# Layer-1 attention behind a mixture of experts: key placement, weight loads and engine orders moved

## The chip, the cores and the metric

The program runs on all 8 cores of one Trainium2 chip. No core waits for another; each computes the shared layers whole or in its own part. The metric is the time of one execution in microseconds, that of the slowest core. Cores 0 to 3 are one die, 4 to 7 the other. Engines: TensorE (PE), VectorE (DVE), ScalarE (ACT), GpSimd (POOL), and SyncE (SP), which here only issues DMAs.

## The reference

Four decoder layers over 8 x 256 rows of width 128. Each has an attention over a context of 64 rows per batch and then a feed-forward part. What the change touches is the second half of layer 0 and the first of layer 1:

```python
def _L0_ffn_ref(x, gate_w, gate_b, w1, b1, w2, b2):   # E = 8, F = 512, TOP_K = 2
    flat = x.reshape(-1, D)
    logits = flat @ gate_w + gate_b
    topv, topi = lax.top_k(logits, TOP_K)
    topw = jax.nn.softmax(topv.astype(jnp.float32), axis=-1).astype(x.dtype)
    routing = jnp.zeros_like(logits).at[jnp.arange(T)[:, None], topi].set(topw)
    def body(acc, params):
        W1e, b1e, W2e, b2e, we = params
        h = jax.nn.gelu(flat @ W1e + b1e, approximate=False)
        out = h @ W2e + b2e
        return (acc + out * we[:, None], None)

def _L1_xattn_ref(query, key, value, attn_mask, Wq, bq, Wk, bk, Wv, bv, Wo, bo):   # H = 16, head size 8
    q, k, v = ...
    scores = jnp.einsum('nhsd,nhtd->nhst', q, k) / np.sqrt(D).astype(np.float32)
    scores = jnp.where(attn_mask == 0, jnp.float32(-jnp.inf), scores)
    attn = jax.nn.softmax(scores, axis=-1)
    out = jnp.einsum('nhst,nhtd->nhsd', attn, v)
    return out @ Wo.T + bo
```

Each is applied to a normalised x and added to it. Layer 1's feed-forward part is a product-key memory, layers 2 and 3 are another attention and another mixture of experts each.

## The kernel before

**The stage.** The function `experts_and_attention` (L1533) holds both halves in one block with one instruction stream per engine; the order in each stream is the order in which the code is written, and semaphores alone tie the streams together.

**The experts** (`TileFFN`, L885). The 2048 rows, twice each, are sorted by expert into 39 tiles of 128 rows. For each tile GpSimd gathers the rows with an indirect DMA (L943) into a ring of 4; TensorE transposes them (L951), multiplies up (L960), transposes the hidden tile (L969) and multiplies down (L981, L982); ScalarE rounds (L1016, L1028) and takes the gelu (L1022); VectorE takes the rests of the roundings (L1044, L1048) and adds the halves of the output (L1055, L1057); SP stores the output rows y to DRAM (L1074), from a ring of 4 as well: L1055 of tile n waits for the store of n - 4.

**What is done meanwhile.** Behind its gather of tile n GpSimd calls `place(n)`: a memset at n = 4, at 5 to 12 the eight placements of the keys (L1220; one head pair's keys kept and the others zeroed, 128 x 512 each), at 13 to 16 the four adds of the bias rows (`BiasRows.add`, L1146). VectorE calls `place_values(n)` at 8 to 11 (L1235). SP issues the four loads of the next attention's weights (`load_attention_weights`, L1513) behind store 24: 512 KB each, 2 MB in all. The six expert weights of layer 2 (`load_expert_weights`, L1523; 1 MB each) are issued once all 16 tiles of the attention are combined.

**The attention** (`NarrowAttention`, L1149), 16 query tiles of 128 rows, all keys of a batch at once. GpSimd fetches the two expert outputs of each row by indirect DMAs (`fetch`, L1244) into a ring of 4, takes the root of the variance (`root`, L1253 to L1255) and adds the output bias (`bias_x`, L1260). VectorE combines (`add_first` L1278, `add_second` L1284, `take_stats` L1289, `aggregate` L1293), takes the maximum of the scores (`reduce`, L1303), subtracts it (`shift`, L1309), inverts the sums (`invert`, L1314), scales (`scale`, L1320) and adds the output product to x (`add_out`, L1327). ScalarE normalises (L1373), stores the transposed x (L1380) and q (L1386), takes the exponential (L1391) and stores the transposed probabilities (`store_p`, L1397). TensorE transposes x (`turn_x`, L1427), makes q (`make_q`, L1431), the scores (`scores`, L1442 and L1444), transposes the probabilities (`turn`, L1453), and multiplies values (`values`, L1463 and L1467) and output (`output`, L1476); `products` (L1100) are 16 small products for the next stage.

**PSUM.** Scores take banks 0 to 3, the transposed probabilities 4 and 5. Bank 6 (PV) holds the value product and the sums, bank 7 (LINE) the output product, the transposed x and q; so `turn_x` waits until q has been stored and until the output product has been added:

```python
        if self.q_made:
            pe.wait_ge(self.q_stored, self.q_made)
        if self.outputs:
            pe.wait_ge(self.out_added, self.outputs)
```

**Lags.** In its round t VectorE reduces t, combines t + 5, inverts t - 3 and adds the output of t - 4; TensorE makes the scores of t + 2, turns x of t + 4, turns the probabilities of t, multiplies the values of t - 1 and the output of t - 2. `keep_busy` (L469) issues matmuls of the identity that nobody reads.

## Time and profile before

| | us |
|---|---|
| median of 3 runs (lowest, highest) | 534.06 (531.83, 534.85) |
| the profiled execution | 536.34 |
| its span, slowest core (core 2) | 534.6 |
| spans of the 8 cores | 525.4 to 534.6 |
| PE busy / PEld busy | 425.7 (80%) / 349.5 (65%) |
| DVE busy | 356.9 (67%) |
| ACT busy / POOL busy | 236.5 (44%) / 219.7 (41%) |

The span runs from the first to the last instruction of the slowest core, and the execution's own time is 1.7 us longer. PE is matmuls, PEld weight loads, which overlap them. Shares of busy time are averages over the whole program; the stage of this case lies at about 106 to 319 us of core 2: expert tiles to 204, attention behind. The granted clock is a share of the full 2.4 GHz. A source line's busy time does not tell who limits a stage; the starts of one line that comes once a tile do, and the idle time written in brackets behind an instruction with what ended it. "issue" stands for time in which the engine waited for nothing that the profile shows, "remote" for a release that it cannot place.

### The profile page before, as it was taken

To read this page: it belongs to the slowest core of one execution; us is meant where nothing else is said; L and a number is where in the kernel's file an instruction comes from. 1 tells how busy PE (TensorE), PEld (TensorE's weight loads), DVE (VectorE), ACT (ScalarE), POOL (GpSimd) and SP (SyncE) were. 2 spreads that over 40 slices of the span, in tenths; PEclk is the share of its full clock that TensorE was granted. 3 is DMA by queue.
4 is the path that set the end of the run, shared out by engine and by line. 5 is a ranking of instruction groups with operands and counts; after the bars stand their busy time and mean duration, and the time that the engine had idled before them with its cause. 6 is when DMAs were issued, how large, how long until landed. Compare 5 with 4: busy or idle time off the path is not lost. (4 is left out here: it accounts for less than half of the span.)

```text
span 534.6 us, 8843 instructions; the slowest of 8 cores (525.4 to 534.6 us)
## 1 busy us (share of the span) xinstructions
PE 425.7 (80%) x3134; PEld 349.5 (65%) x3134; DVE 356.9 (67%) x809; ACT 236.5 (44%) x403; POOL 219.7 (41%) x237
## 2 busy tenths in 40 slices
PE   5769882899899792786878989696887798899686
PEld 5668861598789691243545679585665676688676
DVE  5586949157656453449779967886459994757594
ACT  1337041365456451343555542864469453243342
POOL 3620001699734303787552004894000943100690
PEclk9869975599999887577999996889999989999797
DMA  7893030112223911111004800000764500000900
GB/s 167 274 291 149 1 79 3 29 45 55 55 61 85 171 33 44 29 31 30 21 26 153 326 2 1 1 1 2 256 223 99 221 0 2 1 1 6 309 8 10
DMA packets 23563, 44.14 MB, mean 83 GB/s; under 512 B 3824, under 2 KB 14000, under 8 KB 21600
## 3 DMA queue, kind: packets, MB, share of 16 engines
q1 hardware_dynamic: 21248, 38.91, 23.1%
q0 software_dynamic: 2272, 4.66, 5.0%
q8 instruction: 26, 0.43, 0.3%
q14 instruction: 17, 0.14, 0.1%
HBM read 39.69 MB, written 3.87 MB: 81 GB/s over the span
## 5 line engine op out<-in xcount | busy, mean ns | idle before, releaser
L472 PE MATMUL PS<-identf 128*128 128x128 f32 x354 | 49.3, 302 | 7.5 <-PEq L298 3.4
L472 PEld LDWEIGHTS PS<-identf 128*128 128x128 f32 x354 | 47.5, 217 | 10.6 <-issue 10.3
L943 POOL DMA_INDIRECT RB<-l0f_xn_rows,RB x39 | 37.7, 966 | 39.2 <-PE PS L951 26.2
L2251 POOL TENSOR_TENSOR RW<-RW,RD 128x512 f32<-128x512 f32 x15 | 22.6, 1530 | 70.7 <-DMA RD<-l2f_kept 35.4
L1048 DVE TENSOR_TENSOR l0f_hid_rest<-PS,l0f_hid_high 128x512 fp32r<-128x512 f32 x39 | 26.9, 691 | 31.7 <-ACT l0f_hid_high L1028 30.3
L1244 POOL DMA_INDIRECT RB<-l0f_y_rows,RB x32 | 32.2, 1005 | 30.1 <-DMA l0f_y_rows<-RB 22.6
L981 PE MATMUL PS<-l0f_parts,l0f_hid_high 128*128 x156 | 42.2, 304 | 0.3 <-DVE l0f_hid_rest L1048 0.2
L982 PE MATMUL PS<-l0f_parts,l0f_hid_rest 128*128 x156 | 38.9, 283 | 0.0
L1022 ACT ACTIVATE RB<-PS 128x512 f32<-128x512 f32 x39 | 23.3, 598 | 23.1 <-PE PS L962 19.1
L1913 POOL TENSOR_TENSOR RB<-RW 128x1024 f32<-128x1024 f32 x16 | 30.9, 1964 | 5.7 <-ACT RW L1885 5.7
L981 PEld LDWEIGHTS PS<-l0f_parts,l0f_hid_high 128*128 128x128 f32 x156 | 29.9, 192 | 0.8 <-issue 0.7
L982 PEld LDWEIGHTS PS<-l0f_parts,l0f_hid_rest 128*128 128x128 f32 x156 | 30.0, 192 | 0.0
L2212 ACT ACTIVATE RB<-PS 128x512 f32<-128x512 f32 (+1 forms) x33 | 19.2, 584 | 16.3 <-PE PS L702 10.8
L969 PE MATMUL PS<-identf,RB 128*128 128x128 f32 x156 | 24.3, 280 | 0.0
L1442 PE MATMUL PS<-RW,XT 64*128 64x512 f32 x64 | 22.0, 769 | 2.8 <-DVE RB L1309 2.8
L969 PEld LDWEIGHTS PS<-identf,RB 128*128 128x128 f32 x156 | 20.4, 147 | 5.8 <-issue 0.6
L869 POOL TENSOR_TENSOR RB<-RB,RC 128x1280 bf16<-128x1280 bf16 x1 | 2.3, 2336 | 52.5 <-DVE RB L822 52.5
L1028 ACT ACTIVATE l0f_hid_high<-PS 128x512 fp32r<-128x512 f32 x39 | 23.2, 594 | 1.2 <-PE PS L969 1.2
L1397 ACT ACTIVATE RB<-PS 128x1024 f32<-128x1024 f32 x16 | 16.4, 1024 | 16.1 <-PE PS L1453 15.5
L1941 PE MATMUL PS<-identf,RB 128*128 128x128 f32 x128 | 18.3, 304 | 6.5 <-DVE RB L1865 6.4
L1427 PE MATMUL PS<-identf,RB 128*128 128x128 f32 x16 | 5.7, 356 | 22.1 <-ACT RB L1373 13.8
L1303 DVE TENSOR_REDUCE RB<-PS 128x16 f32<-128x1024 f32 x16 | 19.4, 1210 | 5.0 <-PE PS L1444 5.0
(459 smaller groups left out, 1255.9 us busy)
## 6 DMA issues: line engine op xcount, KB each, us to landing
l0f_y_rows<-RB SPq DMA_DIRECT2D x39, 64.0 KB
l0f_whole<-in_w SPq DMA_DIRECT2D x4, 512.0 KB, 11.7
l0f_whole<-in_w_row SPq DMA_DIRECT2D x4, 512.0 KB, 13.5
l0f_whole<-in_w SPq DMA_DIRECT2D x1, 2048.0 KB, 21.0
RA<-in_wg SPq DMA_DIRECT2D x2, 1024.0 KB, 10.2
RA<-in_wu SPq DMA_DIRECT2D x2, 1024.0 KB, 12.8
RA<-in_wd SPq DMA_DIRECT2D x2, 1024.0 KB, 14.9
RC<-in_wg SPq DMA_DIRECT2D x2, 1024.0 KB, 9.4
```

Of the source, the lines that this page charges most:

```text
L472: pe.matmul(k.PS[:, bank, 0:P], k.identf[:], k.identf[:], start=True, stop=True)
L943: pool.indirect_dma_start(out=self.XG[n % self.RING], out_offset=None, in_=self.xn_rows, in_offset=bass.IndirectOffsetOnAxis(ap=z.index_u[ ...
L969: mm = pe.transpose(self.hid_bank(n)[:, bass.ts(c, P)], self.G[n % self.GRING][:, bass.ts(c, P)], self.k.identf[:])
L981: mm = pe.matmul(out, hh[:, bass.ts(c, P)], both, start=(c == 0), stop=False)
L982: mm = pe.matmul(out, hl[:, bass.ts(c, P)], both, start=False, stop=(c == K0 - 1))
L1022: act.activation(self.G[n % self.GRING], self.up_bank(n), ACT.Gelu).then_inc(self.acted, 1)
L1028: act.activation(self.HH[n % 2], self.hid_bank(n), ACT.Copy).then_inc(self.hh_ready, 1)
L1048: dve.tensor_tensor(self.HL[n % 2], self.hid_bank(n), self.HH[n % 2], ALU.subtract).then_inc(self.hl_ready, 1)
L1244: pool.indirect_dma_start(out=self.rows[t % self.RING][j], out_offset=None, in_=self.f.y_rows, in_offset=bass.IndirectOffsetOnAxis(ap=self ...
L1442: pe.matmul(score[:, bass.ts(h, BLK)], self.QT[t % 4][rows, :], self.Kf[rows, b, :], start=True, stop=False)
L1913: pool.tensor_tensor(*pair_scores(n, h), ALU.add).then_inc(added, 1)
L2251: eng.tensor_tensor(hid, hid, spread, ALU.mult).then_inc(done, 1)
```

## The change

The keys are placed by VectorE at tiles 3, 5, ..., 17 and the values at 8, 10, 12, 14; GpSimd keeps the memset and adds the bias rows at tiles 8, 12, 16 and 20. The attention weights of layer 3 are issued behind the last y store, the first three when 5, 7 and 9 tiles are combined, the fourth with the third; they no longer wait for the bias sums. The six expert weights wait for 11, 12, 13, 14, 15 and 16 combined tiles. The output product goes to columns 256 to 383 of the PV bank. The waits of `turn_x`, `values` and `output` change accordingly. The attention's orders on PE, DVE and ACT are new, the lags are shorter, and 74 `keep_busy` matmuls stand ahead of and between the first steps.

```diff
--- before.py
+++ after.py
@@ -1188,7 +1188,6 @@
         self.score_ready, self.reduced, self.shifted, self.exped = s("score_ready"), s("reduced"), s("shifted"), s("exped")
         self.p_turned, self.p_stored, self.pv_ready = s("p_turned"), s("p_stored"), s("pv_ready")
         self.inverted, self.scaled, self.out_ready, self.out_added = s("inverted"), s("scaled"), s("out_ready"), s("out_added")
-        self.q_made, self.outputs = 0, 0
 
     def heads(self, a):
         return a.rearrange("p (h c) -> p h c", c=C)
@@ -1213,18 +1212,18 @@
     def place(self, pool, n):
         if n == 4:
             pool.memset(self.Vflat, 0.0).then_inc(self.v_placed, 1)
-        elif 5 <= n < 13:
-            h = n - 5
+        elif n in (8, 12, 16, 20):
+            self.sums.add(pool, n // 4 - 2)
+
+    def place_heads(self, dve, n):
+        if 3 <= n < 19 and n % 2:
+            h = (n - 3) // 2
             if h == 0:
-                pool.wait_ge(self.k_kept, 1)
-            pool.tensor_scalar(self.Kh[:, :, h, :], self.keys.rearrange("p (b c) -> p b c", b=B),
-                               self.k.head8[:, h:h + 1], None, ALU.mult).then_inc(self.k_placed, 1)
-        elif 13 <= n < 17:
-            self.sums.add(pool, n - 13)
-
-    def place_values(self, dve, n):
-        if 8 <= n < 12:
-            u, a = divmod(n - 8, 2)
+                dve.wait_ge(self.k_kept, 1)
+            dve.tensor_scalar(self.Kh[:, :, h, :], self.keys.rearrange("p (b c) -> p b c", b=B),
+                              self.k.head8[:, h:h + 1], None, ALU.mult).then_inc(self.k_placed, 1)
+        elif n in (8, 10, 12, 14):
+            u, a = divmod(n // 2 - 4, 2)
             if n == 8:
                 dve.wait_ge(self.bv_loaded, 16)
                 dve.wait_ge(self.v_kept, 1)
@@ -1324,45 +1323,38 @@
         x = self.k.X[:, t, :]
         dve.wait_ge(self.out_ready, t + 1)
         dve.wait_ge(self.biased, t + 1)
-        dve.tensor_tensor(x, x, self.k.PS[:, self.LINE, 0:D], ALU.add).then_inc(self.out_added, 1)
+        dve.tensor_tensor(x, x, self.k.PS[:, self.PV, 2 * P:2 * P + D], ALU.add).then_inc(self.out_added, 1)
 
     def vector(self, dve, own):
-        for t in range(3):
-            self.combine(dve, t)
-        for t in range(NT + 5):
-            if t == 0:
-                self.reduce(dve, 0)
-                self.combine(dve, 3)
-                self.shift(dve, 0)
-                self.combine(dve, 4)
-                continue
-            if t == 1:
-                self.reduce(dve, 1)
-                self.combine(dve, 5)
-                self.shift(dve, 1)
-                self.combine(dve, 6)
-                continue
-            ahead = t + self.AHEAD < NT
-            if t < NT:
-                self.reduce(dve, t)
+        self.combine(dve, 0)
+        self.combine(dve, 1)
+        self.reduce(dve, 0)
+        self.combine(dve, 2)
+        self.shift(dve, 0)
+        self.combine(dve, 3)
+        self.combine(dve, 4)
+        for t in range(NT + 1):
+            following, ahead = t + 1 < NT, t + self.AHEAD < NT
+            if t >= 1:
+                self.invert(dve, t - 1)
             if ahead:
                 self.add_first(dve, t + self.AHEAD)
-            if t < NT:
-                self.shift(dve, t)
+            if t >= 1:
+                self.scale(dve, t - 1)
+            if following:
+                self.reduce(dve, t + 1)
             if ahead:
                 self.add_second(dve, t + self.AHEAD)
-            if 3 <= t < NT + 3:
-                self.invert(dve, t - 3)
+            if t >= 1:
+                self.add_out(dve, t - 1)
+            if following:
+                self.shift(dve, t + 1)
             if ahead:
                 self.take_stats(dve, t + self.AHEAD)
-            if 3 <= t < NT + 3:
-                self.scale(dve, t - 3)
+            if t >= 1:
+                own.mark(count_tile(dve, self.k, self.k.X, t - 1, self.out_added, t, None))
             if ahead:
                 self.aggregate(dve, t + self.AHEAD)
-            if 4 <= t < NT + 4:
-                self.add_out(dve, t - 4)
-            if t >= 5:
-                own.mark(count_tile(dve, self.k, self.k.X, t - 5, self.out_added, t - 4, None))
         own.wait()
 
     def normalise(self, act, t):
@@ -1398,39 +1390,38 @@
 
     def scalar(self, act):
         act.preload_act_table(ACT.Exp)
-        for t in range(3):
+        for t in range(2):
             self.normalise(act, t)
             self.store_x(act, t)
             self.store_q(act, t)
+        self.normalise(act, 2)
+        self.store_x(act, 2)
         self.exp(act, 0)
+        self.store_q(act, 2)
         self.normalise(act, 3)
         self.store_x(act, 3)
-        self.store_q(act, 3)
         self.normalise(act, 4)
         for t in range(NT):
+            self.store_p(act, t)
+            if t + 3 < NT:
+                self.store_q(act, t + 3)
+            if t + 1 < NT:
+                self.exp(act, t + 1)
             if t + 4 < NT:
                 self.store_x(act, t + 4)
-            self.store_p(act, t)
-            if t + 4 < NT:
-                self.store_q(act, t + 4)
-            if t + 1 < NT:
-                self.exp(act, t + 1)
             if t + 5 < NT:
                 self.normalise(act, t + 5)
 
     def turn_x(self, pe, t):
         pe.wait_ge(self.xn_ready, t + 1)
-        if self.q_made:
-            pe.wait_ge(self.q_stored, self.q_made)
-        if self.outputs:
-            pe.wait_ge(self.out_added, self.outputs)
+        if t >= 1:
+            pe.wait_ge(self.q_stored, t)
         pe.transpose(self.k.PS[:, self.LINE, P:2 * P], self.xn[t % 2], self.k.identf[:]).then_inc(self.xt_turned, 1)
 
     def make_q(self, pe, t):
         pe.wait_ge(self.xt_stored, t + 1)
         pe.matmul(self.k.PS[:, self.LINE, 2 * P:3 * P], self.wq, self.XTr[t % 2], start=True,
                   stop=True).then_inc(self.q_ready, 1)
-        self.q_made = t + 1
 
     def scores(self, pe, t):
         k, b, score = self.k, t // 2, self.score[t % 2]
@@ -1457,7 +1448,7 @@
         PS, V, b = self.k.PS, self.V, t // 2
         pe.wait_ge(self.p_stored, t + 1)
         if t >= 1:
-            pe.wait_ge(self.scaled, t)
+            pe.wait_ge(self.out_added, t)
         for u in range(2):
             for q in range(4):
                 pe.matmul(PS[32 * q:32 * q + 32, self.PV, 0:P], V[:, b, q, u, :],
@@ -1470,11 +1461,7 @@
 
     def output(self, pe, t):
         pe.wait_ge(self.scaled, t + 1)
-        pe.wait_ge(self.q_stored, self.q_made)
-        if t >= 1:
-            pe.wait_ge(self.out_added, t)
-        pe.matmul(self.k.PS[:, self.LINE, 0:D], self.oT[t % 2], self.wo, start=True, stop=True).then_inc(self.out_ready, 1)
-        self.outputs = t + 1
+        pe.matmul(self.k.PS[:, self.PV, 2 * P:2 * P + D], self.oT[t % 2], self.wo, start=True, stop=True).then_inc(self.out_ready, 1)
 
     def tensor(self, pe, products):
         k = self.k
@@ -1482,30 +1469,32 @@
         pe.wait_ge(self.f.y_ready, QT0)
         pe.wait_ge(self.k_placed, H // 2)
         pe.wait_ge(self.v_placed, 5)
+        keep_busy(pe, k, 0, 40)
         for t in range(2):
             self.turn_x(pe, t)
+            keep_busy(pe, k, 2, 2)
             self.make_q(pe, t)
-        self.scores(pe, 0)
+            keep_busy(pe, k, 2, 2)
+            self.scores(pe, t)
+            keep_busy(pe, k, 4, 8)
         self.turn_x(pe, 2)
+        keep_busy(pe, k, 4, 2)
         self.make_q(pe, 2)
-        self.scores(pe, 1)
+        keep_busy(pe, k, 4, 8)
         self.turn_x(pe, 3)
-        self.make_q(pe, 3)
+        keep_busy(pe, k, 4, 8)
         for t in range(NT):
+            self.turn(pe, t)
+            if t >= 1:
+                self.output(pe, t - 1)
+            if t + 3 < NT:
+                self.make_q(pe, t + 3)
             if t + 2 < NT:
                 self.scores(pe, t + 2)
+            self.values(pe, t)
             if t + 4 < NT:
                 self.turn_x(pe, t + 4)
-            self.turn(pe, t)
-            if t + 4 < NT:
-                self.make_q(pe, t + 4)
-            if t >= 1:
-                self.values(pe, t - 1)
-            if t >= 2:
-                self.output(pe, t - 2)
             products.multiply(pe, t)
-        self.values(pe, NT - 1)
-        self.output(pe, NT - 2)
         products.multiply(pe, NT)
         self.output(pe, NT - 1)
 
@@ -1514,8 +1503,8 @@
 
     sp.wait_ge(at.k_placed, H // 2)
     sp.wait_ge(at.v_placed, 5)
-    sp.wait_ge(at.sums.added, NB)
     for n, m in enumerate("qkv"):
+        sp.wait_ge(at.combined, 5 + 2 * n)
         sp.dma_start(k.RD[:, bass.ts(n, 1024)], k.dram[f"w{m}3"]).then_inc(k.l3x_loaded, 16)
     sp.dma_start(k.RC[:, 5120:6144], k.dram["wo3"]).then_inc(k.l3x_loaded, 16)
 
@@ -1523,9 +1512,9 @@
 def load_expert_weights(sp, k, at):
 
     sp.dma_start(k.RB[:, 14848:14848 + D], k.dram["bv2"].broadcast_to([P, D])).then_inc(k.l3x_loaded, 16)
-    sp.wait_ge(at.combined, NT)
     for g in range(2):
         for n, m in enumerate("gud"):
+            sp.wait_ge(at.combined, min(NT, 11 + 3 * g + n))
             sp.dma_start(k.RA[:, 6144 * g + 2048 * n:6144 * g + 2048 * (n + 1)],
                          k.dram[f"w{m}2_{g}"]).then_inc(k.l2f_loaded, 16)
 
@@ -1552,8 +1541,7 @@
             sp.dma_start(at.bv, k.dram["bv1"].broadcast_to([P, D])).then_inc(at.bv_loaded, 16)
             for n in range(QT0):
                 f.store(sp, n)
-                if n == 24:
-                    load_attention_weights(sp, k, at)
+            load_attention_weights(sp, k, at)
             load_expert_weights(sp, k, at)
 
         @block.gpsimd
@@ -1578,7 +1566,7 @@
             z.place(dve, own)
             z.weigh(dve, own)
             z.invert(dve, own)
-            f.vector(dve, at.place_values)
+            f.vector(dve, at.place_heads)
             at.vector(dve, Tally(dve, att))
 
         @block.scalar
```

From here on the changed kernel's lines are lower: L1427 is L1419 there, L1431 L1423, L1442 L1433, L1444 L1435, L1453 L1444, L1463 L1454, L1467 L1458, L1476 L1464; on VectorE each is one lower; L1519 is L1508.

PE in one late round of the attention, before (L1442 and L1444 scores of t + 2, L1427 x of t + 4, L1453 probabilities of t, L1431 q of t + 4, L1463 and L1467 values of t - 1, L1476 output of t - 2):

```order
L1442 MATMUL PS<-RW,XT 128x512 x2
L1444 MATMUL PS<-RC,identb 128x512 x2
L1427 MATMUL PS<-identf,RB 128x128
L1453 MATMUL PS<-identf,RB 128x128 x8
L1431 MATMUL PS<-XT,RC 128x128
L1463 MATMUL PS<-RB,XN 32x128 x8
L1467 MATMUL PS<-RB,vmask 32x128 x8
L1476 MATMUL PS<-RC,RB 128x128
```

The scores come first here, and the values of one round wait for the next; with the change (probabilities of t, output of t - 1, q of t + 3, scores of t + 2, values of t, x of t + 4):

```order
L1444 MATMUL PS<-identf,RB 128x128 x8
L1464 MATMUL PS<-RC,RB 128x128
L1423 MATMUL PS<-XT,RC 128x128
L1433 MATMUL PS<-RW,XT 128x512 x2
L1435 MATMUL PS<-RC,identb 128x512 x2
L1454 MATMUL PS<-RB,XN 32x128 x8
L1458 MATMUL PS<-RB,vmask 32x128 x8
L1419 MATMUL PS<-identf,RB 128x128
```

The probabilities' turn moved from behind the scores to the front, the values follow in the same round, and x is turned last.

DVE in one round of the attention, before:

```order
L1303 TENSOR_REDUCE RB<-PS 128x16
L1278 SCALAR_TENSOR_TENSOR X<-RB,X 128x128
L1309 TENSOR_TENSOR RB<-PS,RB 128x1024
L1284 SCALAR_TENSOR_TENSOR X<-RB,X 128x128
L1314 RECIPROCAL RB<-PS 128x128
L1289 BN_STATS stats<-X 128x6
L1320 TENSOR_TENSOR RB<-RB,PS 128x128
L1293 BN_AGGR aggr<-stats 128x2
L1327 TENSOR_TENSOR X<-X,PS 128x128
L197 BN_STATS stats<-X 128x6
```

The reciprocal is of t - 3 here and the add of t - 4. With the change:

```order
L1313 RECIPROCAL RB<-PS 128x128
L1277 SCALAR_TENSOR_TENSOR X<-RB,X 128x128
L1319 TENSOR_TENSOR RB<-RB,PS 128x128
L1302 TENSOR_REDUCE RB<-PS 128x16
L1283 SCALAR_TENSOR_TENSOR X<-RB,X 128x128
L1326 TENSOR_TENSOR X<-X,PS 128x128
L1308 TENSOR_TENSOR RB<-PS,RB 128x1024
L1288 BN_STATS stats<-X 128x6
L197 BN_STATS stats<-X 128x6
L1292 BN_AGGR aggr<-stats 128x2
```

The reciprocal and the scale of t - 1 moved from behind the subtraction to the front, and the add of t - 1 stands between the maximum and the subtraction of t + 1.

SP from the y stores to the layer-2 expert weights, before and with the change in one piece:

```order
-L1074 DMA l0f_y_rows<-RB 128x128 x25
-L1519 DMA RD<-in_wq 128x1024
-L1519 DMA RD<-in_wk 128x1024
-L1519 DMA RD<-in_wv 128x1024
-L1520 DMA RC<-in_wo 128x1024
-L1074 DMA l0f_y_rows<-RB 128x128 x14
+L1074 DMA l0f_y_rows<-RB 128x128 x39
+L1508 DMA RD<-in_wq 128x1024
+L1508 DMA RD<-in_wk 128x1024
+L1508 DMA RD<-in_wv 128x1024
+L1509 DMA RC<-in_wo 128x1024
```

The four loads moved behind the last 14 stores.

## Rows read from the trace of the kernel before

**Rows 1.** Cores: span and mean granted clock:

```profile
core 2: 534.6 us, clock 0.885
...
core 5: 529.8 us, clock 0.842
core 6: 533.1 us, clock 0.831
```

**Rows 2.** Timeline, core 2, DVE: start, duration, instruction, idle before it and its releaser:

```profile
127.33 0.69 DVE L1048 TENSOR_TENSOR l0f_hid_rest<-PS,l0f_hid_high 128x512 fp32r<-128x512 f32 x1 [0.46 <-ACT l0f_hid_high L1028]
...
150.81 0.69 DVE L1048 TENSOR_TENSOR l0f_hid_rest<-PS,l0f_hid_high 128x512 fp32r<-128x512 f32 x1 [1.41 <-ACT l0f_hid_high L1028]
...
179.21 0.69 DVE L1048 TENSOR_TENSOR l0f_hid_rest<-PS,l0f_hid_high 128x512 fp32r<-128x512 f32 x1 [0.78 <-ACT l0f_hid_high L1028]
...
191.87 0.69 DVE L1048 TENSOR_TENSOR l0f_hid_rest<-PS,l0f_hid_high 128x512 fp32r<-128x512 f32 x1 [1.70 <-ACT l0f_hid_high L1028]
```

**Rows 3.** One line, core 2: min/median/max ns, first and last start:

```profile
L1220 POOL TENSOR_SCALAR RW<-RD,head x8: 1585/1588/1868, 106.6 to 126.2; 128x512 f32<-128x512 f32 x8
```

**Rows 4.** Waits, core 2, 100 to 206 us: total us, times, longest:

```profile
DVE RB L1055 <- DMA l0f_y_rows<-RB: 4.3, 1, 4.3
...
PE PS L951 <- issue: 1.3, 1, 1.3
```

**Rows 5.** Timeline, core 6, DVE:

```profile
125.91 0.69 DVE L1048 TENSOR_TENSOR l0f_hid_rest<-PS,l0f_hid_high 128x512 fp32r<-128x512 f32 x1 [0.43 <-ACT l0f_hid_high L1028]
...
148.41 0.69 DVE L1048 TENSOR_TENSOR l0f_hid_rest<-PS,l0f_hid_high 128x512 fp32r<-128x512 f32 x1 [1.40 <-ACT l0f_hid_high L1028]
```

**Rows 6.** One line, core 5, then core 6:

```profile
L1048 DVE TENSOR_TENSOR l0f_hid_rest<-PS,l0f_hid_high x39: 682/692/692, 105.9 to 201.5; 128x512 fp32r<-128x512 f32 x39
...
L1048 DVE TENSOR_TENSOR l0f_hid_rest<-PS,l0f_hid_high x39: 679/692/693, 106.4 to 197.9; 128x512 fp32r<-128x512 f32 x39
```

**Rows 7.** Timeline, core 6, all engines:

```profile
264.22 1.21 DVE L1309 TENSOR_TENSOR RB<-PS,RB 128x1024 f32<-128x1024 f32 x1
...
266.81 0.17 DVE L1293 BATCH_NORM_AGGREGATE aggr<-stats 128x2 f32<-128x6 f32 x1
...
269.21 1.22 DVE L1309 TENSOR_TENSOR RB<-PS,RB 128x1024 f32<-128x1024 f32 x1
...
270.29 0.95 POOL L1244 DMA_INDIRECT RB<-l0f_y_rows,RB  x1 [0.30 <-issue]
```

**Rows 8.** Stretch of core 6: length, PE, PEld, DVE, ACT, POOL busy, clock, DMA share, GB/s:

```profile
265.00:285.00 20.00, 20.00 (x208) 13.15 (x204) 17.61 (x36) 11.42 (x21) 7.90 (x17) 0.81 0.39 125
```

**Rows 9.** Timeline, core 2, DVE, attention:

```profile
259.88 1.21 DVE L1309 TENSOR_TENSOR RB<-PS,RB 128x1024 f32<-128x1024 f32 x1
...
284.36 1.21 DVE L1309 TENSOR_TENSOR RB<-PS,RB 128x1024 f32<-128x1024 f32 x1
...
288.80 1.23 DVE L1309 TENSOR_TENSOR RB<-PS,RB 128x1024 f32<-128x1024 f32 x1
```

**Rows 10.** Waits, core 2, 206 to 320 us:

```profile
PE PS L1427 <- DVE X L1327: 8.2, 5, 2.5
...
DVE RB L1314 <- remote: 5.7, 4, 1.5
```

**Rows 11.** One line, core 6:

```profile
L1235 DVE TENSOR_TENSOR XN<-RD,RB x4: 409/1064/2266, 124.9 to 133.2; 64x256 f32<-64x256 f32 x4
```

**Rows 12.** DMA issues, core 6, 255 to 300 us: median us to landing last:

```profile
RB<-l0f_y_rows,RB POOLq DMA_INDIRECT x8, 2.6
```

**Rows 13.** Timelines, PE: first of core 6, then core 2:

```profile
210.39 0.45 PE L1427 MATMUL PS<-identf,RB 128*128 128x128 f32 x1 [10.28 <-ACT RB L1373]
...
330.81 3.29 PE L472 MATMUL PS<-identf 128*128 128x128 f32 x28
```

**Rows 14.** Two lines, core 6:

```profile
L1303 DVE TENSOR_REDUCE RB<-PS x16: 1191/1224/1225, 218.8 to 297.6; 128x16 f32<-128x1024 f32 x16
...
L1327 DVE TENSOR_TENSOR X<-X,PS x16: 247/280/286, 247.3 to 312.8; 128x128 f32<-128x128 f32 x16
```

## The prediction

> **What bounds the kernel now.** I read the cores first [rows 1]. The slowest, core 2, takes 534.6 us at a mean granted clock of 0.885; core 6 takes 533.1 at 0.831 and core 5 529.8 at 0.842. No core waits for another, so each loses in its own way, and whichever is slowest after the change counts. The change touches only the expert tiles of layer 0 and the attention of layer 1, so I looked for time lost there on each kind of core.
>
> The 39 expert tiles: VectorE's L1048 runs once a tile and shows the pace. On core 2 [rows 2] 13 tiles take 179.21 - 150.81 = 28.40 us, 2.185 each: TensorE's pace at the full clock (2.4 GHz). Two stretches are worse. Tiles 9 to 17 take 23.48 where 8 x 2.185 = 17.5, a loss of 6.0. There GpSimd needs (126.2 - 106.6)/7 = 2.80 us a tile [rows 3] for a gather and the key placement of 1.59 behind it, which is more than 2.185, and the ring of 4 gathered tiles runs dry. 1.3 of the 6.0 is another wait in that place, the second load of the expert numbers [rows 4], so placement costs 4.7. Then 3 tiles take 12.66 instead of 6.56, a loss of 6.1: VectorE waits 4.3 us for a store of y [rows 4], since 2 MB of weights, issued at store 24, lie ahead of it. On core 6 [rows 5] the first stretch takes 22.50, so placement costs 22.50 - 17.5 - 1.3 = 3.7; of the second loss it has 0.5. Core 5 goes by (201.5 - 105.9)/38 = 2.52 a tile at clock 0.81 [rows 6], nearer to GpSimd's 2.80; I give it a loss of 1.1.
>
> The attention, 16 query tiles: on core 6 one tile takes 269.21 - 264.22 = 4.99 us [rows 7] and TensorE is busy 20.00 of 20 us at clock 0.81 [rows 8]. On core 2, four tiles take 284.36 - 259.88 = 24.48, 6.12 each [rows 9], at clock 1: TensorE's turn_x waits 8.2 us for the add of the output product, and VectorE's invert 5.7 us for something that the profile calls remote [rows 10], that is, for values whose matmuls look finished. Five rounds go this way; the next one takes 288.80 - 284.36 = 4.44, which is about all that VectorE has to do for a tile.
>
> **The change, part by part.** The sum is made for each core against its span in the profiled execution, 536.34 us with 1.7 outside the span; that run is 2.3 above the median of the runs, 534.06.
>
> *Keys placed by VectorE.* GpSimd loses 8 x 1.59 and its pace becomes one gather, or gather and bias add every fourth tile, which the ring covers. Gain: 3.7 on core 6, 4.7 on core 2, 1.1 on core 5. VectorE takes 8 operations of 128x512; its L1048 of that size takes 0.69, and it sits idle 0.78 before it in a usual tile [rows 2], so a placement hides. Beside GpSimd it may not: the placement of values, 0.41 at best, took up to 2.27 [rows 11]. I put 0.5 for collisions between 0 (all hidden) and 3.7 (each as long as what it cures; a rival below). Behind these on VectorE's queue stand the halves of the hidden tile that TensorE waits for.
>
> That row is where the Trainium skill speaks against this part: "SBUF — State Buffer", section "SBUF: two separate sides", says that VectorE and GpSimd share one port pair as an exclusive lock, and that a gather issued by GpSimd stands still while VectorE holds it. By it nothing is gained by the move where the two overlap; the trace agrees so far as the 2.27 goes.
>
> *Attention weights behind all stores.* SP's queue then holds 39 stores in a row and no wait. Gain: 6.1 on core 2, 0.5 on core 6, 0 on core 5. What they cost comes back inside the attention: 2 MB at tiles 5, 7 and 9 and 6 MB at 11 to 16 (before: 6 MB after tile 16), passing the queues that the fetches of y rows use. A fetch lands 2.6 us after its issue now [rows 12]. I take 1.0 for all, between 0 (the transfers fall between fetches) and 8 (second rival).
>
> *Output product in the bank of the value product.* It adds no instruction. turn_x waits only for the stored q; in exchange values(t) waits for the add of t-1 and no longer just for the scale. In the new order that add has its place right behind the second half of a fetched row, so it is early.
>
> *The new orders.* VectorE's own work stays: reduce, subtract, reciprocal, scale, add and the four steps of a fetched tile, at most the 4.44 of [rows 9]. TensorE's work stays too: 4.99 at 0.81. The loop through both now runs over two tiles: VectorE from the inversion to the end of the subtraction 4.1, exp 1.1, then TensorE's turn, output, q, scores and values 4.24 at full clock or 5.0 at 0.81, with handing over 9.5 to 10.3: 4.75 or 5.13 a tile. The fetch loop is close to it: from a finished aggregate at 266.98 through GpSimd's root, bias and two fetches to the second landing at 270.29 + 2.6 = 272.9 [rows 7, 12] is 5.9, with handing over 6.1, and 3.6 on VectorE: 9.7 for two tiles, 4.85. So core 2 gains 5 x (6.12 - 4.85) = 6.4 and gives back 0.4 in some four tiles that took 4.44: 5.0 net, rounded. Core 6 stays at 4.99: 0. The bound the other way: if what is called remote stays in the loop at its 1.5 us, core 2's gain falls to 2.
>
> *The start.* TensorE idles 10.28 us on core 6 before its first turn_x [rows 13]. The change puts 40 matmuls of keep_busy there. 14 of them took 3.29 at full clock (28 records) [rows 13], 0.235 each: 9.4, hidden; at 0.81 they take 0.289: 11.6 from the last y, some 0.7 into the gap, which ends 2.0 late. Reduce(0) now stands ahead of the third fetched tile, 0.6 more. Core 6: +2.6. Core 2, whose gap is the same at full clock: +1.0. 34 more keep_busy, 8.0 us at 0.235, stand between the steps of the first rounds, which the fetches pace; they hide unless a step is ready behind eight of them, so I bound the start at 0 and 3.5.
>
> *The tail.* From the start of the last reduce to the end of the last add core 6 takes 312.8 + 0.3 - 297.6 = 15.5 [rows 14], since the loop lags behind by four tiles. The new chain: reduce 1.2, second half 0.35, add 0.25, subtract 1.2, exp 1.06, turn 1.23, copy 1.02, values 1.3, reciprocal 0.95, scale 0.26, output 0.52, add 0.28 = 9.6 and some eleven handovers of 0.15: 11.3. Gain 4.2; on core 2 3.3, its tail being shorter.
>
> **Sum.** Core 6: -3.7 + 0.5 - 0.5 + 1.0 + 2.6 + 0 - 4.2 = -4.3, so 528.8. Core 2: -4.7 + 0.5 - 6.1 + 1.0 - 5.0 + 1.0 - 3.3 = -16.6, so 518.0. Core 5: -1.1 + 0.5 + 1.0 + 2.6 - 4.2 = -1.2, so 528.6. Layers 2 and 3 are untouched, some 220 us a core. The slowest is at 528.8, against 534.6: 5.8 less. On the profiled run 530.5; on the median's scale **528.3 us**. The gain of one die is mostly thrown away, since the other becomes the slowest. Own range of this case: 525 to 532 (collisions 0 to 1.5, transfers 0 to 3, start 0 to 3.5).
>
> **Rivals.**
> 1. *The second die gains as the first does.* For it: its tiles run at clock 1 in parts, and its start may keep the clock instead of paying for it. Against: 20.00 of 20 us busy [rows 8]. Price: core 6 then comes to about core 2's sum, 518.0, and with 1.7 outside the span and 2.3 less for the median to 517.4. Chance 0.13.
> 2. *Weight transfers in the attention stretch the fetch loop (slower).* It runs over two tiles at 9.7 us plus d, the lateness of a landing. Bound of d from below 0, from above the 4.3 us that a store waited behind such weights [rows 4]. Against core 6's 4.99 a tile it decides from (9.7 + d)/2 = 4.99, d = 0.3; the kernel as a whole is slower by over 0.5% from d = 2.7, where 8 tiles take 1.2 more each. With d = 3: 8 x 1.36 = 10.9 less the 1.0 already counted, 528.3 + 9.9 = 538.2. Against it: each of these transfers is issued a tile after the last, where before 2 MB went at once and filled the queues. Chance 0.12.
> 3. *Die 1 at clock 0.81 from the first expert tile*, as core 5 is now [rows 6]. With the stalls gone its cores work more densely. Core 6 would take 95.6 for 38 tiles where it took 197.9 - 106.4 = 91.5 [rows 6]: +4.1 and no gain from placement, 533.1 + 4.1 - 0.6 = 536.6, on the median's scale 536.0. Chance 0.10. The Trainium skill, "TensorE: Matmul & The Clock Gate", section "Seeing it yourself", has a limiter that takes a whole die to 13/16 of its clock under dense load; the 0.81 agrees, but in the same stretch die 0 ran the same matmuls at 1.00.
> 4. *The relief does not come*: VectorE's placement collides with the gathers, and core 6 keeps its 3.7. 528.3 + 3.7 = 532.0. For it the 2.27 of [rows 11]; against it that only eight of 39 tiles carry a placement, each with 0.78 idle beside it. Chance 0.15. That the weights are loaded late is certain from the queue; that the orders change nothing is possible on die 1 and is in the forecast.
>
> **How the numbers follow.** Forecast 0.50, rivals 0.13, 0.12, 0.10, 0.15. A measurement of this kernel can tell 0.5% from no change, 2.7 us: faster is below 531.4, slower above 536.7. Faster: 0.44 of the forecast and 0.13: 0.57. Same: 0.06 of the forecast, 0.15 and half of the third, 0.05: 0.26. Slower: 0.12 + 0.05 = 0.17. The range 517 to 537 leaves out most of the second rival, half of the third's spread and the lower end of the first: 0.2.
>
> **What would show it.** L1048's pace on core 6 between tiles 9 and 17 at about 2.2 us plus the 1.3; no wait for y stores on any core; the turn_x wait for the add gone on core 2 and its tiles at 4.8; core 6's at 5.0; last reduce to last add near 11. The prediction is wrong if core 6 or 5 is not among the slowest, if fetched rows are waited for in mid-attention by more than 1 us a tile, if the placements take over 1 us each, or if die 1 shows another clock in the expert tiles.

## The result, and the profile after

The kernel did not get faster but slower: 538.9 us median of 4 runs (537.7 to 540.2) against 533.6 (531.8 to 534.9) before, a ratio of 1.0094, 95% interval 1.006 to 1.0128. The forecast was 528.3, the range ended at 537. In some executions the cores of a die ran at a lower clock and took longer: the time of a run below is the median of all its executions, its ratio is of the others alone, for which the kernel before had medians of 533.7, 533.4 and 533.6 us on the three chips of those runs. The profiled execution after took 537.67 us; its cores:

```profile
core 2: 527.8 us, clock 0.912
core 3: 535.9 us, clock 0.904
core 4: 532.0 us, clock 0.906
core 5: 519.7 us, clock 0.931
core 6: 528.6 us, clock 0.921
core 7: 535.7 us, clock 0.892
```

To see where it went I cut each core's block in four by VectorE's lines that [rows 2, 14] show: first to last L1048 (tiles), from there to the first reduce (start), first to last reduce (middle), last reduce to the end of the last add (tail). Means over the eight cores of one profiled execution each, in us:

| kernel | tiles | start | middle | tail | sum |
|---|---|---|---|---|---|
| before | 92.9 | 20.9 | 80.7 | 14.2 | 208.7 |
| after | 86.8 | 15.8 | 96.5 | 10.7 | 209.8 |

So three parts gain 14.7 together and the middle of the attention loses 15.8. It loses unevenly, 91.8 us on core 5 and 100.8 on core 2; core 3, the slowest here, has 97.2 and besides a tail of 14.1. The table makes the loss look too small: its row of before comes from an execution in which cores 4 to 7 had lower clocks in the tiles [rows 6], with a mean span of 529.6 us over the cores. A second trace of before (before_look below) has 521.6, tiles of 89.2 and a middle of 78.8. Against that one the three parts gain 10.5, the middle loses 17.7, and the block grows by 7, not by 1.

The rows of core 2 that answer to [rows 14] and, in the tiles, to [rows 2]:

```profile
L1302 DVE TENSOR_REDUCE RB<-PS x16: 1214/1217/1223, 206.4 to 307.2; 128x16 f32<-128x1024 f32 x16
...
L1326 DVE TENSOR_TENSOR X<-X,PS x16: 276/278/289, 225.9 to 317.1; 128x128 f32<-128x128 f32 x16
...
L1048 DVE TENSOR_TENSOR l0f_hid_rest<-PS,l0f_hid_high x39: 673/692/692, 103.7 to 190.5; 128x512 fp32r<-128x512 f32 x39
```

What waits on core 2 from 206 to 320 us (total, times, longest):

```profile
DVE X L1277 <- DMA RB<-l0f_y_rows,RB: 20.8, 7, 4.2
...
PE PS L1464 <- DVE RB L1319: 14.6, 7, 4.3
...
DVE RB L1313 <- PE PS L1458: 13.0, 14, 2.6
```

No add of the output product holds `turn_x` any more (`values` waits for one once, 0.9 us) and nothing is called remote, as [rows 10] had it. In their place VectorE waits for fetched rows, TensorE's output product for VectorE's scale, and VectorE's reciprocal for TensorE. One such round on core 2 (start, duration; idle before and what ended it):

```profile
234.26 0.17 DVE L1292 BATCH_NORM_AGGREGATE aggr<-stats 128x2 f32<-128x6 f32 x1
...
237.41 0.33 SPq L1508 DMA_DIRECT2D RD<-in_wv  x1
237.78 0.43 SPq L1509 DMA_DIRECT2D RC<-in_wo  x1
237.88 0.94 POOL L1243 DMA_INDIRECT RB<-l0f_y_rows,RB  x1 [0.30 <-issue]
...
239.43 0.96 DVE L1313 RECIPROCAL RB<-PS 128x128 f32<-128x128 f32 x1 [0.24 <-PE PS L1458]
...
244.51 0.35 DVE L1277 SCALAR_TENSOR_TENSOR X<-RB,X 128x128 f32<-128x128 f32 x1 [4.12 <-DMA RB<-l0f_y_rows,RB]
244.78 0.28 DVE L1319 TENSOR_TENSOR RB<-RB,PS 128x128 f32<-128x128 f32 x1
245.11 0.80 PE L1464 MATMUL PS<-RC,RB 128*128 128x128 f32 x2 [4.16 <-DVE RB L1319]
```

Read it from the second row on. SP issues 1 MB just ahead of the second fetch, and the rows land 244.51 - 237.88 = 6.6 us after its issue, where [rows 12] had 2.6. VectorE's order has the first half of that tile (L1277) between the reciprocal and the scale of another. The scale is ready at 240.4 and stands 4.1 us behind a row that it has no use for; TensorE idles 4.16. The first row tells how tight this loop is. A fetch is issued behind the root of an earlier tile's variance, so behind that tile's aggregate, and VectorE asks for the row two tiles on, here 240.39 - 234.43 = 5.96 us after the aggregate's end. The prediction's own sum from a finished aggregate to the second landing was 5.9, with handing over 6.1: there is no room for any lateness. Between 226 and 300 us core 2 has four such waits, 1.35 to 4.22 us, the latest landing 6.7 us after its issue. TensorE's granted clock falls behind them:

```profile
206.00:226.00 20.00, 17.46 (x154) 14.24 (x154) 11.63 (x26) 7.84 (x16) 14.90 (x26) 1.00 0.18 53
226.00:246.00 20.00, 13.69 (x153) 8.30 (x149) 13.52 (x30) 9.25 (x16) 12.00 (x20) 0.93 0.35 110
246.00:266.00 20.00, 15.62 (x153) 8.84 (x153) 13.39 (x31) 9.01 (x15) 10.65 (x18) 0.84 0.36 126
266.00:286.00 20.00, 15.51 (x153) 8.72 (x151) 12.66 (x29) 9.01 (x15) 8.63 (x16) 0.84 0.52 172
```

These are stretches of core 2 in the columns of [rows 8]: the clock is 1.00 through the start and falls with the loads.

### The profile page after: what moved, and what is told of

Its sections match the earlier page's. It is cut to its first block and busy times, and to the rows that moved or that the text cites. A ratio compares the mean times of both kernels' runs of the same rounds, so it can differ in the third digit from the quotient of the medians.

```text
span 535.9 us, 9155 instructions; the slowest of 8 cores (519.7 to 535.9 us)
## 1 busy us (share of the span) xinstructions
PE 441.4 (82%) x3298; PEld 364.5 (68%) x3298; DVE 362.9 (68%) x817; ACT 238.0 (44%) x403; POOL 205.6 (38%) x229
## 5 line engine op out<-in xcount | busy, mean ns | idle before, releaser
L472 PE MATMUL PS<-identf 128*128 128x128 f32 x518 | 68.9, 293 | 7.1 <-PEq L298 3.3
L472 PEld LDWEIGHTS PS<-identf 128*128 128x128 f32 x518 | 66.6, 208 | 10.6 <-issue 10.0
L1048 DVE TENSOR_TENSOR l0f_hid_rest<-PS,l0f_hid_high 128x512 fp32r<-128x512 f32 x39 | 26.9, 691 | 24.5 <-ACT l0f_hid_high L1028 24.4
L1383 ACT ACTIVATE RB<-RB 128x1024 f32<-128x1024 f32 x16 | 16.9, 1056 | 19.9 <-DVE RB L1308 19.9
L2200 ACT ACTIVATE RB<-PS 128x512 f32<-128x512 f32 (+1 forms) x33 | 19.1, 583 | 14.2 <-PE PS L702 10.7
L2182 PE MATMUL PS<-XT,RA 128*128 128x256 f32 x64 | 18.6, 415 | 6.6 <-DVE RW L2212 6.6
L1313 DVE RECIPROCAL RB<-PS 128x128 f32<-128x128 f32 x16 | 15.3, 956 | 12.5 <-PE PS L1458 12.5
L969 PE MATMUL PS<-identf,RB 128*128 128x128 f32 x156 | 23.6, 274 | 0.0
L1929 PE MATMUL PS<-identf,RB 128*128 128x128 f32 x128 | 17.6, 295 | 6.9 <-DVE RB L1853 6.9
L1277 DVE SCALAR_TENSOR_TENSOR X<-RB,X 128x128 f32<-128x128 f32 x16 | 5.1, 318 | 25.6 <-DMA RB<-l0f_y_rows,RB 25.6
L1853 DVE SCALAR_TENSOR_TENSOR RB<-RB,RW,PS 128x1024 f32<-128x1024 f32 x16 | 20.0, 1278 | 3.1 <-ACT PS L1885 3.1
```

The source lines that it names most:

```text
L472: pe.matmul(k.PS[:, bank, 0:P], k.identf[:], k.identf[:], start=True, stop=True)
L969: mm = pe.transpose(self.hid_bank(n)[:, bass.ts(c, P)], self.G[n % self.GRING][:, bass.ts(c, P)], self.k.identf[:])
L1048: dve.tensor_tensor(self.HL[n % 2], self.hid_bank(n), self.HH[n % 2], ALU.subtract).then_inc(self.hl_ready, 1)
L1853: dve.scalar_tensor_tensor(A[h], A[h], v8[n][:, h, 7:8], SG[h % 2], ALU.is_ge, ALU.mult).then_inc(g_ready, 1)
```

## The experiments

Theories: *W*, the weights sent in mid-attention; *O*, the new order on VectorE, which puts a fetched row ahead of the scale; *C*, the clock by itself; *L*, a lock between VectorE and GpSimd in the tiles. Each ratio is to the kernel before in runs on the same chip. The parts (tiles, start, middle, tail) are means over the cores of one profiled execution each.

**w_late.** All ten loads behind the last combined tile.

```diff
+    sp.wait_ge(at.combined, NT)
     for n, m in enumerate("qkv"):
-        sp.wait_ge(at.combined, 5 + 2 * n)
...
+    sp.wait_ge(at.combined, NT)
-            sp.wait_ge(at.combined, min(NT, 11 + 3 * g + n))
```

> The changed kernel with all ten weight loads (2 MB and 6 MB) issued only when all 16 tiles are combined. Reference: before 533.6, changed 538.9 us. Theory W (the weights sent in mid-attention delay the landing of the fetched rows, which took 5 to 9 us there instead of 2.6; VectorE stands at the first half of a fetched row, and the scale and the output product behind it): landings return to 2.6 to 4 us, first to last reduce shrinks from 92 to 101 us to about 80, time about 524. Theory O (the order alone is at fault, the first half standing ahead of the scale, so that the fetch loop is the bound at 6 us or more a tile whatever SP sends): landings shorten but the middle stays above 90, time 536 to 540. Theory C (TensorE's clock falls to 0.50 in the gaps for a reason of its own): the clock still falls four times in the middle, time 535 to 540.

526.1 us, 0.9843 (0.9799 to 0.9887); middle 82.3. Landings are back at 2.6 and the clock of core 2 stays at 1.00:

```profile
RB<-l0f_y_rows,RB POOLq DMA_INDIRECT x20, 2.6
```

```profile
246.00:266.00 20.00, 17.65 (x199) 10.32 (x199) 17.76 (x38) 11.70 (x20) 13.74 (x23) 1.00 0.11 28
266.00:286.00 20.00, 17.24 (x189) 10.25 (x190) 17.17 (x36) 10.81 (x19) 10.34 (x21) 1.00 0.31 90
```

W holds: the loads cost the middle 96.5 - 82.3 = 14.2 us. C falls as a cause of its own in this stage: without the waits the clock stays up. Waits for rows do not go to nothing, as the room of 5.96 us lets one expect: from first to last reduce core 2 still waits 10.2 us for them in L1277, where it waited 20.9 (6.4 and 7.6 of that in the first three rounds). So 10.7 of the 16.7 us that this core gains are these waits themselves.

**w_back.** Both loads at their old places: the 2 MB behind store 24, the 6 MB behind the last combined tile.

> The changed kernel with both weight loads where they were before: 2 MB behind the store of tile 24, 6 MB when 16 tiles are combined. Theory W: the middle about 80 us as in the other run; the expert tiles lose up to 6 us at tiles 30 to 33 on cores at the full clock, so about 530, some 6 above the run with all loads late. Theory O or C: 536 to 545.

527.1 us, 0.9885 (0.9844 to 0.9927); middle 82.5, tiles 90.4 against 86.8. The wait for a y store is back (3.9 us on core 0), so taking the 2 MB out of the tiles is worth 3.6 us there.

**adds_last.** Weights where the change has them, VectorE's round in another order: the four steps of a fetched tile stand at its end.

```diff
             if t >= 1:
                 self.invert(dve, t - 1)
-            if ahead:
-                self.add_first(dve, t + self.AHEAD)
-            if t >= 1:
                 self.scale(dve, t - 1)
...
             if following:
                 self.shift(dve, t + 1)
+            if ahead:
+                self.add_first(dve, t + self.AHEAD)
...
+                self.add_second(dve, t + self.AHEAD)
```

> The changed kernel, weights where the change puts them, with VectorE's four steps of a fetched tile moved to the end of the round, behind the subtraction. Theory W with the blocking order as its carrier: a late landing stops only the end of a round; the scale and output product no longer wait, TensorE keeps its clock longer; the middle 84 to 90 us, time about 530. Theory O: nearly all the loss goes, about 525. If only the lateness itself counts (the fetch loop bounds whatever the order): no gain, 537 to 541.

520.3 us, 0.9756 (0.9702 to 0.981); middle 80.0. It is better than anything expected. The transfers are all there and rows still land late, with the median of the change (3.6) but at most 4.8 on core 2 where the change has 6.7. It costs almost nothing:

```profile
RB<-l0f_y_rows,RB POOLq DMA_INDIRECT x17, 3.6
```

```profile
DVE X L1277 <- DMA RB<-l0f_y_rows,RB: 5.3, 3, 3.0
...
DVE RB L1313 <- PE PS L1455: 3.5, 4, 1.4
...
PE PS L1461 <- DVE RB L1319: 2.7, 11, 0.3
```

The three waits for rows all lie in the first 14 us behind the first reduce. After that VectorE waits for no row, late as some are, and core 2's rounds take 4.88 us. The reason can be read from two rows, an aggregate and the first half two tiles on:

```profile
246.86 0.18 DVE L1292 BATCH_NORM_AGGREGATE aggr<-stats 128x2 f32<-128x6 f32 x1
...
255.48 0.34 DVE L1277 SCALAR_TENSOR_TENSOR X<-RB,X 128x128 f32<-128x128 f32 x1
```

That is 255.48 - 247.04 = 8.44 us of room where the change has 5.96, against a loop of 6.1 and a lateness of up to 4.8 - 2.6 = 2.2. So the new order does two things at once: nothing that TensorE waits for stands behind a row, and the row is asked for 2.5 us later. Which of the two pays how much was not separated; in these rounds the second alone removes the wait.

**late_adds_last.** Both cures.

> Both cures at once: VectorE's steps of a fetched tile at the end of the round, and all weight loads behind the last combined tile. If the late landings and the order are one chain (a landing hurts only because the scale and the output product stand behind it): nothing is added to the 520.3 of the order alone, 518 to 522, middle 79 to 81. If they are two losses: 520.3 less the 12.7 that the late loads gave, about 508 to 512.

526.2 us, 0.978 (0.9722 to 0.9837); middle 79.7. The median is outside the first answer's 518 to 522. The ratio gives 0.978 x 533.4 = 521.7, just inside, and the middle agrees; the profiled execution lost its time behind the block, where cores 2, 3, 6 and 7, at granted clocks of 0.76 to 0.81, take 220 to 226 us to the end and the others 211 to 216. So in the stage of this case the second cure adds nothing to the first. W and O are one chain: a late landing is the cause, the order leaves no room for it and carries it to TensorE, and either cut takes away the loss, the late loads nearly and the order wholly.

**w_experts_late.** The 6 MB late, the 2 MB as in the change.

> The changed kernel with the six expert weights (6 MB) behind the last combined tile, and the 2 MB of attention weights at 5, 7 and 9 combined tiles as in the change. All loads late gave 526.1 and the middle 82.3 us, the change 538.9 and 96.5. If the loss goes by megabytes: a quarter of it stays, 529 and a middle near 86. If it goes by the number of late landings: 3 of 9 stay, 530 and 87. If the 2 MB do it alone, since they come first: 538 and 95.

531.7 us, 0.9932 (0.9898 to 0.9965); middle 88.7. So the 2 MB cost 6.4 us and the 6 MB 7.8. Of the expectations the second, 3 of 9 late landings with 530 us and a middle of 87, is nearest: 0.9932 of 533.4 is 529.8, and the middle is 1.7 above it. A quarter is too little.

**no_busy.** The keep_busy matmuls left out; nothing reads their results. They are 82 by the code, 40 and 42, not the 74 that stands in the change's description or the 34 between the steps that the prediction has.

> The changed kernel without the 74 matmuls of keep_busy. Theories W and O: the middle stays at 92 to 101 us; the start changes by at most 2 us, since the fetches pace it, time 538 to 541. Theory C: without them the clock is at 0.50 through the start, some 5 us longer, and 543 or more. If they delay ready steps: 2 to 4 us less, 535 to 537.

538.4 us, 1.0073 (1.0032 to 1.0113); start 17.5 against 15.8. On core 2 the granted clock of the start is 0.67 without them and 1.00 with them (before, over 206 to 230 us, 0.53):

```profile
195.00:225.00 30.00, 14.46 (x73) 6.88 (x74) 12.28 (x30) 7.90 (x17) 21.60 (x34) 0.67 0.16 49
```

```profile
195.00:225.00 30.00, 26.90 (x231) 22.50 (x230) 12.99 (x32) 7.97 (x18) 21.76 (x36) 1.00 0.17 49
```

The second row is the change's. They gain 1.7 us of the start, and I had priced them as a loss. In the time of the whole kernel nothing of it is seen: the intervals of 1.0073 and 1.0094 overlap.

**b_weights.** The kernel before with only the weight loads of the change (a few lines of SP's code).

> The kernel before with only the weight loads of the change: behind the last store, at 5, 7 and 9 and at 11 to 16 combined tiles. The tiles lose the wait for y stores, 3.1 us on average. Theory O (a late landing costs what stands behind the first half on VectorE; before, that is the subtraction, and no scale): the middle of the attention, 80.7, grows to 84 to 88, time 533 to 537. If lateness alone counts: the middle grows by the 14 it grew under the change, 543 to 546. If the old order, which lags by more tiles, hides it all: 530.

536.1 us, 1.003 (0.9986 to 1.0075), no difference that can be told; tiles 87.2, middle 87.8. The old order is hit as well, by 7 us (9 against before_look below) where the new one is hit by 14.

**line_bank.** w_late with the output product back in the bank of q and x.

```diff
-        pe.matmul(self.k.PS[:, self.PV, 2 * P:2 * P + D], self.oT[t % 2], self.wo, start=True, stop=True).then_inc(self.out_ready, 1)
+        pe.wait_ge(self.q_stored, min(t + 4, NT))
+        pe.wait_ge(self.xt_stored, min(t + 5, NT))
+        pe.matmul(self.k.PS[:, self.LINE, 0:D], self.oT[t % 2], self.wo, start=True, stop=True).then_inc(self.out_ready, 1)
...
         pe.wait_ge(self.xt_stored, t + 1)
+        if t >= 4:
+            pe.wait_ge(self.out_added, t - 3)
```

> The changed kernel with all weights late (526.1 us, 0.9843 of before; middle 82.3) and the output product back in the bank of q and x, where q of t + 3 must then wait until the output of t - 1 has been added. If the new bank is what makes the new order work: one scale, product and add, 1.1 to 1.5 us, comes into TensorE's round, the middle grows by 8 to 16 us, time 534 or more. If there is room for it on TensorE: the middle stays within 2 us, 526 to 528.

551.4 us, 1.0327 (1.0262 to 1.0393); middle 103.7. The ratio and its interval rest on a single execution, while all six took 542 to 564 us. On cores 4 to 7 of the profiled one the middle is 100.1 us where w_late has 82.2, 18 more; on the others, whose clocks in mid-attention were lower, it is 103 to 110. So the new bank carries the new order, and 18 us is what this order loses in this arrangement without it; an order made for the old bank was not tried.

**before_look.** The kernel before once more, for its trace.

> The kernel before, unchanged, for its trace beside the others of this call. The four kernels run so far held a granted clock of 1.00 through all 39 expert tiles on every core, and the tiles took 86.6 to 87.2 us; before, cores 4 and 5 stood at 0.81 for them and took 94.8 and 95.6. If the clock of 0.81 belongs to that one execution: cores 4 to 7 at 1.00 here, tiles 90 to 94 us on every core (the two stalls are left). If it belongs to the order of work before: 0.81 on some of them again.

534.0 us in the profiled execution. Cores 4 to 7 have 1.00 in the tiles, but for short falls to 0.50; tiles 89.2, middle 78.8. So the 0.81 of [rows 6] was of that execution, as far as two tell. The middle has two rhythms in the old order: five rounds of 6.1 us or none. Before, cores 0 to 3 had them, here 4 to 7 (and so in b_keys below, 82 against 74 to 75), and in b_apart_late cores 0 to 3 again (82 against 74 to 77). No kernel with both the new order and the new bank has that pattern.

**b_keys.** The kernel before with only the change's placement of keys, values and bias sums.

> The kernel before with only the placement of keys, values and bias sums of the change. Theory P (GpSimd's placements starved the gathers): the expert tiles 3.7 to 4.7 us shorter on cores at the full clock, 89 on average for 92.9; attention as before; 533.6 - 4 = 529.6. Rival (VectorE's placements collide with the gathers): each placement over 1 us, tiles unchanged, 533 to 535.

535.7 us, 0.9998 (0.9946 to 1.005). The first 17 steps of the tiles, L1048 of tile 1 to tile 18, take 42.3 against 43.4 and 43.1 in the two traces of before, so of the 4 us expected about one comes, and the time shows none of it. Five placements take 0.67, three 2.03. On core 2:

```profile
116.08 2.02 DVE L1224 TENSOR_SCALAR RW<-RD,head 128x512 f32<-128x512 f32 x1
...
116.52 1.29 POOL L1146 TENSOR_TENSOR X<-X,RD 128x512 f32<-128x512 f32 x1
```

The placement is longer by 1.35, about the length of GpSimd's add of the bias rows beside it. GpSimd runs ahead of VectorE by seven tiles, so its adds at tiles 12, 16 and 20 come while VectorE places at 5, 9 and 13; the add at tile 8 meets no placement.

**b_apart_late.** That kernel with the adds moved away, and all loads late as in w_late (that part of the edit is not shown).

```diff
-        elif n in (8, 12, 16, 20):
-            self.sums.add(pool, n // 4 - 2)
+        elif n in (22, 25, 28, 31):
+            self.sums.add(pool, (n - 22) // 3)
```

> The kernel before with key and value placement on VectorE, the adds of the bias rows at tiles 22, 25, 28 and 31, and all weight loads behind the last combined tile; the old orders. Theory L: no placement over 0.7 us, tiles 1 to 18 39.2 us for the 43.4 of before, tiles 29 to 34 10.9 for 14.0; the attention as before; about 534 - 7 = 527. Without the lock's relief 42.4 stays and it is 530.

527.9 us, 0.986 (0.9808 to 0.9913); tiles 83.0, their first 17 steps 38.7, tiles 29 to 34 10.9 for 14.0. L is shown: seven placements take 0.68 at most, and only the one at tile 15, now beside the add at tile 22, takes 2.04. The long placement moved with the add.

**best.** adds_last with the adds moved in the same way.

> The changed kernel with VectorE's steps of a fetched tile at the end of the round, as in the run that took 520.3 us (0.9756 of before), and GpSimd's four adds of the bias rows at tiles 22, 25, 28 and 31 instead of 8, 12, 16 and 20. Three of VectorE's eight key placements take 2.03 us instead of 0.67 in every run with the adds at 8, 12, 16 and 20; each of the three lies beside an add of 1.29 us, and each costs the tiles 1.1 us. Theory L (the two engines lock each other out): all eight take 0.67, tiles 1 to 18 take 39.2 us instead of 42.4, time 0.6% lower, about 517. Rival (the three long ones have another cause, or the adds cost as much at their new place): 42.4 stays, or the tiles behind 22 lengthen by 3; 520.

519.6 us, 0.9728 (0.9659 to 0.9797); tiles 83.2, start 15.8, middle 79.7, tail 10.4: 189.1 for the block of 208.7. Placements on core 2:

```profile
L1223 DVE TENSOR_SCALAR RW<-RD,head x8: 644/646/2007, 113.4 to 145.4; 128x512 f32<-128x512 f32 x8
```

One placement still takes 2.01, that of tile 15. The tiles are 3.6 us shorter than with adds_last and the block 3.9, and the ratio is no lower beyond its interval. Part of the gain is given back in the later layers, whose code is the same, by cores 2 to 5: 220 to 223 us from the last add to the end, where core 0 takes 209. Cores 0 and 3 over 374 to 430 us:

```profile
374.00:430.00 56.00, 47.11 (x199) 35.97 (x198) 46.24 (x69) 30.10 (x57) 25.04 (x17) 0.97 0.25 77
```

```profile
374.00:430.00 56.00, 52.79 (x199) 43.02 (x200) 46.67 (x78) 30.95 (x60) 24.56 (x16) 0.81 0.27 77
```

## Why the prediction was wrong

The step that failed is a term of the sum: *transfers inside the attention, 1.0 us*. It measured 14.2 (w_late against the change). The rival for it was written down, second in the list at 0.12, and decided the sign. It had the mechanism, a fetch loop longer by the lateness of a landing. That its price, 538.2 with d = 3, came within 0.7 us of the result is in part luck: it counted 10.9 us in eight equal tiles where the runs show 14.2 in fewer and longer ones, up to 9.2 us from reduce to reduce on core 2, and it stood on a sum whose other terms were off as well. Rows did land up to 6.7 - 2.6 = 4.1 us late, inside the 4.3 that I had taken from the store's wait. What I got wrong was to take 1.0 out of 0 to 8 as the likeliest, and 8 as the end. I argued that each transfer would fall between two fetches, from its size, and never asked what a single late row stops or how much room the loop has: the room in the new order is 5.96 us, and the prediction's own loop 5.9 to 6.1. I read VectorE's new order for its sum and its loops, not for what stands behind each wait: the first half of a fetched row is the only step of the round that waits for DRAM, and the scale, and all of TensorE's work behind it, stand in its queue. The two orders shown ahead of the prediction have it in their second row. TensorE's clock then added to it, 0.84 on core 2 where w_late has 1.00; how much was not measured by itself.

The other steps, in the order of the sum:

- *Keys on VectorE, 3.7 to 4.7 gained*: 0.9 (43.4 to 42.5 over 17 steps). GpSimd is relieved, but three collisions took its place, each of which lengthens a tile's step from 2.19 to 3.28 us. With two of them gone b_apart_late gains 43.4 - 38.7 = 4.7, the size that was predicted. On core 2 after the change:

```profile
115.39 2.02 DVE L1223 TENSOR_SCALAR RW<-RD,head 128x512 f32<-128x512 f32 x1
...
115.84 1.28 POOL L1146 TENSOR_TENSOR X<-X,RD 128x512 f32<-128x512 f32 x1
```

  This is the fourth rival, at 0.15. It had the mechanism and not the partner that counts, which is the bias add. A placement beside an add is longer by the whole add, 1.35 for 1.29. A gather costs little: on core 6 after the change the first placement ends 0.1 us before the gather beside it does and takes 0.48, while those that outlast their gather take 0.67, and core 2's tiles with such a placement still take 2.19 or 2.20.

```profile
L1223 DVE TENSOR_SCALAR RW<-RD,head x8: 480/676/2031, 109.5 to 145.3; 128x512 f32<-128x512 f32 x8
```

  By the section "SBUF: two separate sides" ("SBUF — State Buffer" of the Trainium skill) the two engines lock their shared ports against each other for a whole instruction. The trace agrees in that one engine stands still for as long as the other's instruction takes, 2.02 against 0.67. The section gives the ports to the one that starts first; by the rows the placement starts 0.45 us ahead of the add and is yet the one that waits, so here the measurement decides.
- *Weights behind all stores, 6.1 on core 2, 0.5 on core 6*: right on core 2. Tiles 29 to 34 take 10.9 on every core; before 17.0 on core 2 and 12.5 on core 6, where the 1.6 gained is in part the clock of 0.81 gone.
- *New bank, no cost, turn_x free*: right, and line_bank prices what depends on it at 18 us.
- *New orders, core 2 at 4.85 a tile, core 6 unchanged*: not to be seen in the changed kernel. With adds_last core 2's rounds do take 4.88; in w_late, with the order of the change, those of core 0 switch between 4.77 and 4.9 to 5.9, since the loop through the fetch has no room. The middle of w_late, 82.3, is no shorter than the 80.7 or 78.8 of before, but start and middle are cut at another place in the new order; start, middle and tail together are 108.8, for 115.8 and 113.4 in the two traces of before. Core 6 and core 2 no longer differ as the sum had them differ.
- *The start, 1.0 to 2.6 lost*: wrong in sign. Last tile to first reduce went from 20.9 to 15.8, but much of it is only the first reduce standing ahead of the third tile. From the last tile to the third reduce it went from 34.7 to 33.0 in w_late, so a gain of 1.7 is left where a loss was forecast. The keep_busy matmuls, priced as a loss, shorten the start by as much.
- *The tail, 15.5 to 11.3*: on core 6 303.9 to 313.8 + 0.3, 10.2. Mechanism right, the gain 5.3 instead of 4.2.
- *The second die stays at 0.81 and decides*: it did not; after the change all cores had 1.00 in the tiles. The limiting clock was a matter of the execution and not of these two orders, as far as before_look tells, and my sum for core 6 rested on one profile.

With the loads' 14.2 in place of the 1.0, the forecast of 528.3 would have been 541.5, for the measured 538.9. That this is near does not make the rest of the sum right: the terms above miss on both sides, and the core that it took for the slowest was not.

## What to carry to other kernels

On an in-order engine ask of each wait that can be late what stands behind it; a step that waits for a DMA belongs at the end of the round, behind the steps that other engines wait for. Count, too, how much room a loop through a DMA has, from what releases the transfer to where its data are asked for. The one move did both here, 8.44 us of room for 5.96, and turned a change that cost 0.9% into one that gains 2.4%, with the same transfers running. When a step moves from GpSimd to VectorE, look which SBUF operations GpSimd still has beside it, and move those to rounds where VectorE has none. And a forecast for eight cores should not rest on which core of one execution ran at a lower clock.

## What the runs showed of the hardware

A key placement on VectorE, 128x512 from SBUF to SBUF, takes 0.48 us when it ends before the GpSimd gather beside it, 0.67 when it outlasts the gather, and 2.03 beside a GpSimd add of 1.29. Rows fetched by an indirect DMA land 2.6 us after their issue (median), 3.6 with loads of 0.5 to 1 MB between them, and up to 6.7 on core 2. 82 matmuls that nobody reads hold the granted clock of the start at 1.00 instead of 0.67; the start is 1.7 us shorter with them. A loop in which two engines wait for each other over several tiles can hold either of two rhythms (4.6 or 6.1 us a tile) with the same code, one die in one and the other in the other; what starts it I did not find.
